# The first cross attention of a six-stage network, rewritten in float32 with mask and maximum as rows of the score product

### What does this kernel compute?

```python
x        # 4 x 256 x 256      ctx_1024   # 4 x 4096 x 256
mask     # 1 x 1 x 256 x 4096: 1 for the keys below lenS2[0] (at least 3072), else 0, the same for every query

def _L0_xattn_ref(q, k, v, mask, wq, bq, wk, bk, wv, bv, wo, bo):     # 16 heads of 16 channels
    qh = _split_heads(q @ wq + bq)
    kh = _split_heads(k @ wk + bk)
    vh = _split_heads(v @ wv + bv)
    logits = jnp.einsum('bhqd,bhkd->bhqk', qh, kh) / jnp.sqrt(16)
    logits = logits + mask * -1000000000.0
    attn = jax.nn.softmax(logits, axis=-1)
    out = jnp.einsum('bhqk,bhkd->bhqd', attn, vh)
    ...
    return out @ wo + bo
```

### Which lines change?

The first cross attention is written anew. Queries, keys and values are made in float32; the heads are spread over four groups of 32 partitions, 16 rows of channels, one row with the mask against -1e9 and one with the negated maximum against 1. A score then takes one float32 product of 32 rows, and mask and maximum are already in it: the bias add on VectorE is gone, ScalarE takes the exponential straight from PSUM, and VectorE takes the plain maximum. The context comes in already transposed and the values stay in SBUF. The two passes become one stream: in every slot the scores of batch b (`set`) stand first, then a quad of the maxima of the next batch (`quad`, 18 ahead), then the products with the values of the slot before (`use`), with projections in some slots. Three PSUM tiles of 1024 go round. Queries in three bfloat16 parts are still made, on GpSimd, for the long path. The decision on the flag moves behind the short path, which now always runs; its looks at the context and the mask stand between the maxima. The host hands over the mask transposed as well.

The diff, cut to its core; the code of the listing above is removed for it (`split_queries` and `survey` whole), and `scale_mask` now loads the mask itself and runs behind the short path, for the long one only.

```diff
-def layer_norm(c, x_from, x, xn, xnT, ident, tag):
+def layer_norm(c, x_from, x, xn, xnT, ident, tag, fetch=None, fill=None):
...
+class ShortTiles:
+        self.maskT = sb("maskT", [P, 2 * TPC, S])
+        self.qp, self.kp = sb("qp", [P, B, 4, S]), [sb(f"kp{i}", [P, 4, 2 * CH]) for i in range(2)]
+        self.v = [sb(f"v{i}", [P, 2 * TPC, 16, 17]) for i in range(2)]
+        self.fixed = sb("fixed", [1, 2 * CH])
...
+    def load(self, sp, a):
+        sp.dma_start(self.wq[:], a["L0_xattn_wq"].rearrange("(k p) n -> p k n", p=P)).then_inc(self.q_w_in, 16)
...
+        sp.wait_ge(self.consts, 4)
+        for x in range(4):
+            for i in range(2):
+                sp.dma_start(self.kp[i][32 * x + 16:32 * x + 17, :, :],
+                             a["mask_1x1xSxS2_fk1"][0, 0, 0:1, LAST:S2].unsqueeze(1).broadcast_to([1, 4, 2 * CH])).then_inc(self.rows_in, 16)
+            sp.dma_start(self.qp[32 * x + 16:32 * x + 17, :, :, :].rearrange("o b g q -> o b (g q)"),
+                         self.fixed[:].unsqueeze(1).broadcast_to([1, B, 2 * CH])).then_inc(self.rows_in, 16)
...
+    def fill(self, pool):
+        pool.memset(self.fixed[:], -1.0e9).then_inc(self.consts, 1)
+        pool.memset(self.qp[:], 0.0).then_inc(self.consts, 1)
+        for i in range(2):
+            pool.memset(self.kp[i][:], 1.0).then_inc(self.consts, 1)
+        for i in range(2):
+            pool.memset(self.v[i][:], 1.0).then_inc(self.consts, 1)
...
+def short_attention(c, tiles, a, xnT, qs, o_rows, short, piece_in, ident, tag):
...
+    SLOTS = 16
+    AHEAD = SLOTS + 2
...
+    def projections(b, j):
+        if j == 3 or j == 7:
+            return ("keys", b + 2, j // 4) if b + 2 < B else None
+        if b >= 0 and (j == 11 or j == 15):
+            return ("values", b + 1, j // 4 - 2) if b + 1 < B else None
+        return None
+    order = [("queries", 0, 0), ("queries", 0, 1), ("keys", 0, 0), ("keys", 0, 1), ("values", 0, 0), ("values", 0, 1)]
+    for i in range(AHEAD):
+        order.append(("quad", i // SLOTS, i % SLOTS))
+        if i < SLOTS and projections(-1, i):
+            order.append(projections(-1, i))
+        if i == SLOTS:
+            order.append(("turn", 0, 0))
+    for b in range(B):
+        for j in range(SLOTS):
+            order.append(("set", b, j))
+            q = b * SLOTS + j + AHEAD
+            if q < B * SLOTS:
+                order.append(("quad", q // SLOTS, q % SLOTS))
+            if b > 0 or j > 0:
+                order.append(("use", b if j else b - 1, (j - 1) % SLOTS))
+            if projections(b, j):
+                order.append(projections(b, j))
+            if q % SLOTS == 0 and q <= B * SLOTS:
+                order.append(("turn", q // SLOTS - 1, 0))
+    order.append(("use", B - 1, SLOTS - 1))
+    order.append(("pack", 0, 0))
+    order.append(("pack", 0, 1))
...
+    for what in order:
+        kind, b, j = what
+        if kind == "use":
+            continue
+        pair[what] = len(freed)
+        if kind == "quad":
+            freed += [(reduced, value("quad")), (reduced, value("quad"))]
+        elif kind == "set":
+            freed += [(probs, value("set")), (probs, value("set"))]
+        elif kind in ("keys", "values", "queries"):
+            freed.append(({"keys": ku_kept, "values": v_kept, "queries": q_kept}[kind], value(kind)))
+        elif kind == "turn":
+            freed.append((turned_kept, value(kind)))
+        else:
+            freed.append((step, 5))
...
+            def spread_heads(to, at, source):
+                for x in range(4):
+                    for e in range(2):
+                        sp.dma_start(to(x, e), source(16 * (4 * e + x))).then_inc(at, 16)
+            def spread_keys(b, u):
+                sp.wait_ge(ku_kept, 2 * b + u + 1)
+                if b >= 2:
+                    sp.wait_ge(set_scored, 2 * ((b - 2) * SLOTS + 8 * u + 8))
+                    sp.wait_ge(scored, 2 * ((b - 2) * SLOTS + 8 * u + 8))
+                spread_heads(lambda x, e: kp[b % 2][32 * x:32 * x + 16, e::2, u * CH:(u + 1) * CH], keys_in[b % 2][u],
+                             lambda p: ku[u][p:p + 16, :, :])
+            def put_maxima(b):
+                sp.wait_ge(turned_kept, b + 1)
+                for x in range(4):
+                    sp.dma_start(qp[32 * x + 17:32 * x + 18, b, :, :].rearrange("o g (i q) -> o (g i) q", i=QT),
+                                 negT[8 * x:8 * x + 8, :]).then_inc(max_in[b % 2], 16)
...
+            for b in range(B):
+                if b + 2 < B:
+                    sp.wait_ge(v_kept, 2 * b + 2)
+                    w.load_ctx(sp, a["ctx_t"], b + 2)
+                if b > 0:
+                    sp.wait_ge(o_kept, 2 * b)
+                    sp.dma_start(o_rows.ap()[b - 1], out_sb[(b - 1) % 2][:]).then_inc(o_out[(b - 1) % 2], 16)
+                if b + 2 < B:
+                    spread_keys(b + 2, 0)
+                if b + 1 < B:
+                    put_maxima(b + 1)
+                if b + 2 < B:
...
+            def load_piece(n):
+                if n >= 2:
+                    pool.wait_ge(seen, n - 1)
+                if n < 8:
+                    source = a["ctx_1024"][n // 2, n % 2 * (LAST // 2):(n % 2 + 1) * (LAST // 2)].rearrange("(p t) c -> p (t c)", p=P)
+                else:
+                    source = a["mask_1x1xSxS2_fk1"][0, 0, (n - 8) * P:(n - 7) * P, 0:LAST]
+                pool.dma_start(lead[n % 2][:], source).then_inc(piece_in[n % 2], 16)
...
+            def room(what, i=0):
+                u = pair[what] + i
+                if u >= 3:
+                    pe.wait_ge(*freed[u - 3])
...
+            def quad(b, j):
+                u, g, q = j // 8, j // 2 % 4, j % 2
+                if j == 0 and b == 0:
+                    pe.wait_ge(w.rows_in, 12 * 16)
+                    pe.wait_ge(q_in, 8 * 16)
+                if j == 0 and b == 1:
+                    pe.wait_ge(q_in, 4 * 8 * 16)
+                if j % 8 == 0:
+                    pe.wait_ge(keys_in[b % 2][u], 8 * 16 * (b // 2 + 1))
+                for i in range(2):
+                    room(("quad", b, j), i)
+                    for y in range(2):
+                        rows = slice(32 * (2 * i + y), 32 * (2 * i + y) + 32)
+                        mm = pe.matmul(duo(("quad", b, j), i)[:, y * CH:(y + 1) * CH], qp[rows, b, g, q * P:(q + 1) * P],
+                                       kp[b % 2][rows, g, u * CH:(u + 1) * CH], start=True, stop=True)
+                    mm.then_inc(scored, 1)
+            def score_set(b, j):
+                k, e = j // 2, j % 2
+                if j == 0:
+                    pe.wait_ge(max_in[b % 2], 64 * (b // 2 + 1))
+                for i in range(2):
+                    room(("set", b, j), i)
+                    for h in range(2):
+                        for y in range(2):
+                            rows = slice(32 * (2 * i + y), 32 * (2 * i + y) + 32)
+                            mm = pe.matmul(duo(("set", b, j), i)[:, y * 512 + h * S:y * 512 + (h + 1) * S],
+                                           kp[b % 2][rows, 2 * e + h, k * P:(k + 1) * P], qp[rows, b, 2 * e + h, :],
+                                           start=h == 0, stop=True, skip_group_check=True)
+                    mm.then_inc(set_scored, 1)
+            def use_set(b, j):
+                k, e = j // 2, j % 2
+                if j % 8 == 0:
+                    pe.wait_ge(v_kept, 2 * b + j // 8 + 1)
+                if j < 2:
+                    if b == 0:
+                        pe.wait_ge(zeroed, 2)
+                    else:
+                        pe.wait_ge(o_kept, 2 * b)
+                pe.wait_ge(probs, 2 * (b * SLOTS + j) + 2)
+                for h in range(2):
+                    for x in range(4):
+                        head = 4 * (2 * e + h) + x
+                        mm = pe.matmul(out[e][32 * x:32 * x + VW, h * S:(h + 1) * S], v[b % 2][:, k, head, :],
+                                       prob_of(b, j, x // 2)[:, (x % 2 * 2 + h) * S:(x % 2 * 2 + h + 1) * S],
+                                       start=k == 0 and h == 0, stop=True, skip_group_check=True)
+                mm.then_inc(used, 1)
...
+                elif kind == "set":
+                    n = b * SLOTS + j
+                    for i in range(2):
+                        act.wait_ge(set_scored, 2 * n + i + 1)
+                        if n >= 2:
+                            act.wait_ge(used, n - 1)
+                        act.activation(prob_of(b, j, i)[:], duo(what, i)[:], ACT.Exp).then_inc(probs, 1)
...
+            def look_at(n):
+                dve.wait_ge(piece_in[n % 2], 16 * (n // 2 + 1))
+                if n < 8:
+                    dve.tensor_reduce(part[:, n:n + 1], lead[n % 2][:], AX.X, ALU.max, apply_absolute_value=True).then_inc(seen, 1)
+                else:
+                    dve.tensor_reduce(low[:, n - 8:n - 7], lead[n % 2][:], AX.X, ALU.min).then_inc(seen, 1)
...
```

(209 more changed lines are left out.)

534 lines of the change are left out of this document (112 added, 422 removed).

### Where does the old version spend its time?

One profiled execution on the slowest core, in us unless ns is written; L12 is line 12 of the kernel. 1 busy time (PEld: TensorE's weight loads), 2 busy tenths in 40 slices (PEclk: granted clock), 3 DMA queues, 4 the chain that ended last, 5 costly groups with the idle time before them and its releaser, 6 DMA issues. The chain is left out here.

```text
span 2415.8 us, 30246 instructions
## 1 busy us (share of the span) xinstructions
PE 1911.1 (79%) x11015; PEld 967.3 (40%) x11015; DVE 1311.9 (54%) x1874; ACT 959.3 (40%) x1265; POOL 83.0 (3%) x99
## 2 busy tenths in 40 slices
PE   2167978875446947889999999999999999996634
PEld 1133413323334633223544445454455444663422
DVE  3537878876341122334554556554475455894567
ACT  1022217770121102112555535555355553672424
POOL 0012100001011020000000000000000000000000
PEclk7588859997767978999999999999999999997767
DMA  7396840012022421000000000000000000000000
GB/s 301 111 164 120 150 99 28 27 36 66 14 89 96 142 83 61 18 20 24 10 18 10 18 18 10 18 10 18 18 9 18 9 18 1 1 1 13 1 35 18
DMA packets 76416, 116.16 MB, mean 48 GB/s; under 512 B 8535, under 2 KB 64603, under 8 KB 75356
## 3 DMA queue, kind: packets, MB, share of 16 engines
q1 hardware_dynamic: 70216, 89.90, 14.6%
q10 hardware_dynamic: 4544, 20.45, 2.3%
q0 software_dynamic: 1536, 4.20, 0.5%
HBM read 89.15 MB, written 24.90 MB: 47 GB/s over the span
## 5 line engine op out<-in xcount | busy, mean ns | idle before, releaser
L1957 DVE TENSOR_TENSOR a_acc<-a_acc,a_slot 128x1024 f32<-128x1024 f32 x216 | 261.6, 1221 | 351.5 <-ACT a_slot L1872 351.4
L1895 DVE TENSOR_REDUCE a_best_c<-a_duo 128x2 f32<-128x1024 f32 x256 | 301.0, 1220 | 186.2 <-PE a_duo L1727 186.2
L1727 PE MATMUL a_duo<-a_keys,a_query 64*128 64x512 f32 x1024 | 245.1, 598 | 32.0 <-ACT a_value L1834 21.7
L1737 PE MATMUL a_duo<-a_query,a_keys 64*128 64x256 f32 x2048 | 256.0, 389 | 6.1 <-DVE a_duo L1948 5.2
L1881 ACT ACTIVATE a_duo<-a_shift 128x1024 f32<-128x1024 f32 x202 | 208.0, 1030 | 126.1 <-DVE a_best_c L1895 118.0
L1872 ACT ACTIVATE a_slot<-a_duo 128x1024 f32<-128x1024 f32 x224 | 217.2, 1021 | 71.2 <-PE a_duo L1737 71.2
L1699 PE MATMUL a_duo<-a_ctxT,a_wk 128*64 128x512 f32 x1024 | 242.0, 596 | 1.1 <-PEq L1541 1.1
L1704 PE MATMUL a_duo<-a_wv,a_ctxT 128*64 128x512 f32 x1024 | 240.4, 593 | 0.0
L1737 PEld LDWEIGHTS a_duo<-a_query,a_keys 64*128 64x128 f32 x2048 | 187.5, 187 | 109.0 <-issue 83.5
L1751 PE MATMUL a_out<-a_slot,a_value 128*64 128x256 f32 x1792 | 218.7, 386 | 5.3 <-ACT a_slot L1872 5.3
L1367 DVE CUSTOM_DVE_ANT_0 b_junk<-b_duo,b_bias_sb 128x512 bf16<-128x512 f32 x256 | 159.1, 687 | 76.3 <-PE b_duo L1450 76.0
(11 more groups left out here) (353 smaller groups left out, 1855.7 us busy)
## 6 DMA issues: line engine op xcount, KB each, us to landing
a_ctxT<-ctx_t_in SPq DMA_DIRECT2D x32, 512.0 KB, 3.5
lead<-ctx_in ACTq DMA_DIRECT2D x4, 3072.0 KB, 31.1
b_keys<-k SPq DMA_DIRECT2D x96, 128.0 KB, 4.4
e_win<-L_ffn_W_in_in SPq DMA_DIRECT2D x8, 1024.0 KB, 6.4
k<-b_work SPq DMA_DIRECT2D x16, 384.0 KB, 5.3
v<-b_stage SPq DMA_DIRECT2D x16, 272.0 KB, 5.4
b_room<-v SPq DMA_DIRECT2D x8, 544.0 KB, 5.1
m<-mask_1x1xSxS_fk_in ACTq DMA_DIRECT2D x1, 4096.0 KB, 13.6
```

The lines of the kernel that those rows point to most:

```text
L1727: mm = pe.matmul(item_duo(t, q)[:, o * CH:(o + 1) * CH], query[rows, g, b * S + q * P:b * S + (q + 1) * P], keys[rows, g, ch * CH:(ch + 1) ...
L1737: mm = pe.matmul(set_duo(turn(b, k), at)[:, o * 512 + i * S:o * 512 + (i + 1) * S], keys[rows, g, k * P:(k + 1) * P], query[rows, g, b * S ...
L1895: dve.tensor_reduce(best_c[:, ch, first + q:first + q + 5:4], item_duo(t, q)[:].rearrange("p (o n) -> p o n", o=2), AX.X, ALU.max).then_in ...
L1957: dve.tensor_tensor(acc[:, at, :], acc[:, at, :], probabilities(b, k, at), ALU.add).then_inc(summed, 1)
```

### How long did it take before?

| | before |
|---|---|
| median of three runs | 2430.81 us (2423.19 to 2433.76) |
| the profiled execution's own time | 2417.57 us |
| its span | 2415.8 us |
| TensorE (PE) busy | 1911.1 us, 79% |
| VectorE (DVE) busy | 1311.9 us, 54% |
| ScalarE (ACT) busy | 959.3 us, 40% |
| mean granted TensorE clock | 0.885 |

### What did the forecast say?

Slots with quads were taken as TensorE-bound: 202 us, plus 43 without quads, 35 projections, 10 looks, make 290; with 95 ahead and 3 for the decision, 388 instead of 541, so 2278 us. Predicted 2280 us, between 2225 and 2345.

### What happened to the run time?

Change in run time: -6.8%.

| | before | after |
|---|---|---|
| median | 2427.39 us (4 runs, 2423.19 to 2433.76) | 2263.12 us (4 runs, 2260.11 to 2268.29) |
| ratio, after to before | | 0.9323, interval 0.9292 to 0.9355 |
| the profiled execution's span | 2415.8 us | 2263.7 us |
| mean granted TensorE clock | 0.885 | 0.918 |

What follows compares the result with a forecast made beforehand.

Steps and rivals of the forecast that it cites:

- The gain was told as the bias add gone and the maxima hidden: First 541 us: bias add (150 us on VectorE) removed, both passes in one stream, maxima hidden behind the other batch's products.
- The old stretch was cut at 322 us into maxima and weights: Kernel before, first 541 us: 322 us mainly of maxima and preparation, then 218 us of weights.
- A slot of the stream: New attention stream: 4.4 us per slot with some overlap, bound by TensorE; 46 slots with quads make 202 us.
- The ten looks were to cost 10 us in the stream: New attention stream: delays by the looks at the context add 10 us.
- Ten projections, put at 35 us: New attention stream: ten projections inside the slots add 35 us.
- Slots without a quad at 2.4 us: New attention stream: 18 slots without quads, bound by ScalarE at 2.4 us each, make 43 us.
- About 95 us ahead of the first set: Ahead of the slots: layer norm, queries, spreading of heads, 18 quads at 2.35 us and first maxima's round trip, about 95 us.
- The way to slower, strips of 32 rows that don't overlap: TensorE in the stream: no strip overlap, slot 8.2 us, stage about 625 us, 2515 us in all; chance of slower 0.05.

### Why was the prediction right, and which of its steps were not?

The forecast was 2280 us, between 2225 and 2345. The kernel took 2263.12 us; the stage that the change acts on ended at 384.2 us (the flag at 385.4) where the forecast said 388, and the profiled executions lie 152.1 us apart where it said 153 (the medians 164.3). That the sum came so close is in part luck, as errors in its terms made up for each other.

The main cause is twofold, and the traces place it. Two thirds, 104 of the 152 us, come from ahead of the attention: its first maximum begins at 46.1 us instead of 150.5. Of that, 51 us go with the looks at context and mask that the flag needs; with these alone put ahead again, through the new kernel's two buffers, the first maximum began at 97.2 us and the kernel took 2306.9 us, 43.8 more. Some 53 us are preparation that is no longer there. With the looks, the bias add and the two passes all put back (2394.3 us), the first maximum still came at 95.5 us. In the trace of before, scaling and turning the mask stand from 82.0 to 92.3 us, and 45.1 us pass between the flag, made at 105.3, and the first maximum, with the turning of the context in them and a wait of 14.5 us for the keys' parts to come back from device memory; what each of these costs by itself was not tried. The other third, 52.5 us, lies in the attention, 338.1 us instead of 390.6. TensorE is busy there for as long as before (321.1 us, 323.8 before): it waits less, and its granted clock is 0.94 instead of 0.83. What one float32 product in place of the three bfloat16 parts, or the third PSUM tile, gives by itself was not tried.

That the looks can hide in the stream, and that the stream is short, rests on VectorE having no bias add left. With it put back the kernel took 2354.4 us, 91.3 more: only 13 us of it through the slot with maxima, which grew from 4.30 to 4.58 us, and 21 in the slots at the end without maxima. In the rest VectorE had no room for the looks: the scores on TensorE waited for its maxima, 20.9 us, and in the stretch with maxima the granted clock was 0.87 instead of 0.98 and the matmuls took 282 us instead of 234. The clock fell behind such waits (0.55 in the 6.2 us that follow one of 2.35 us); that they are what lowered it was not tried by itself. With the bias add put back and the looks ahead as well, the kernel took 2350.9 us, 3.5 less than with the bias add alone, so the looks hide only where the bias add is gone; these prices can't be added. Maxima between the scores of another batch are worth 40.1 us: with the same instructions in passes the kernel took 2303.3 us. Little of that is in the slot, as a slot of both costs 4.30 us against 2.27 and 2.15 apart, some 5 us over 46; the rest is mostly waits that show between the passes.

Point by point:

- *The gain was told as the bias add gone and the maxima hidden.* Its larger part lies ahead of the attention, 104 of 152 us. The sum held that part, with 95 us for all that stands ahead of the first set of scores, but did not name it.
- *The old stretch was cut at 322 us into maxima and weights.* The old maxima run to 342.2 us and the old second products begin at 350.9, so some 20 of the 218 us read as weights were still maxima. Nothing in the sum hangs on it.
- *A slot of the stream (scores, maxima of the next batch, products) was put at 4.4 us, bound by TensorE.* It is 4.30, and TensorE's but for 0.27 us. But its terms were mis-sized and made up for each other: the scores (set), at most 2.0 us in the sum, are 0.96; the products with the values, 1.2, are 0.99; the maxima's products (quad), 1.7, are 2.35. The step that failed is that both halves of the quad were taken to run without a wait. The second takes over the PSUM tile of the first exponential and waits for it, and so the halves run in a row. Side by side, as when the products were put ahead of the quad, both took 1.14 us.
- *The ten looks were to cost 10 us in the stream.* They cost 4.5: with them ahead the sets ran for 276.3 us instead of 280.8. Ten projections, put at 35 us, were busy for 37.1.
- *Slots without a quad at 2.4 us.* They take 2.15 us, by ScalarE, whose two exponentials of 128x1024 are 2.04 us at their mean of 1.02.
- *About 95 us ahead of the first set.* It began at 98.95. Some 6 us of that are in the layer norm and were not foreseen, as the part on the hardware shows.
- *The way to slower, strips of 32 rows that don't overlap.* Eight 256-column float32 matmuls on four strips took 0.96 us from start to start; eight of 128 rows took 3.65 (160.53 to 164.18 in the projections of the values). The strips overlap nearly fully. The Trainium skill, "TensorE: Matmul & The Clock Gate", section "Measured speedup vs the span model", has four row tiles of 32, at 512 columns, at 3.07 times the speed. The trace here has 3.8 times from start to start, and 3.2 from the first start to the last end (1.16 against 3.72 us); the trace decides.

### What carries over to other kernels?

Look first at what runs before a stage can begin: a decision that nothing needs until later can go behind the work, and its scans cost 4.5 us of 33 when another engine sets the pace. Work taken off an engine pays in what then fits beside it, so price it with its neighbours in place: the bias add cost 91 us, of which 13 showed in an undisturbed slot with maxima. And write out the turns of the PSUM tiles for a slot: the order decided whether a quad's halves (2.35 us) or a set's halves stood in a row, and putting the products ahead of the quad, which looked better by the matmuls alone, took 2284.4 us, 21 more.

### What did the runs show of the hardware?

In the layer norm a small VectorE instruction took 5.83 us. The timeline of the kernel after:

```profile
7.20 6.95 POOL L1016 MEMSET b_kp<- 128x4096 f32 x2
...
12.06 5.83 DVE L114 TENSOR_SCALAR n_var<-n_mv 128x8 f32<-128x8 f32 x1
14.11 3.75 POOL L1018 MEMSET b_v<- 128x2176 f32 x2
```

It took 0.17 us before, and its other five executions in the new kernel do too. Here it ends at 17.89 us, as GpSimd's new memsets do at 17.86; the layer norm statistics of VectorE, before it, ran beside these memsets at their usual 2.71 us. The same delay (5.5 to 5.8 us) stands in all six experiments, which all keep the memsets. The Trainium skill, "SBUF — State Buffer", section "Who interferes with whom", says that VectorE in a two-port mode, which tensor_scalar can enter, and GpSimd lock one another out. The trace fits this, and here the wait lasted through the memset that was running and two more behind it; in which mode the instruction ran it does not show. That it would vanish with the memsets elsewhere was not tried.

The other surprise is the clock: with the bias add, one more VectorE instruction per PSUM tile of scores, the granted TensorE clock of the stretch with maxima fell from 0.98, nearly all at 2.4 GHz, to 0.87, some of it at 1.2, and 2019 matmul instructions took 281.8 us where 2021 had taken 234.2. The clock alone doesn't make all of that: 234.2 times 0.98 over 0.87 is 264 us, an estimate from the two means; the rest was not traced to a cause.
